# Block transposes on VectorE with moves over DRAM, and keys times weights, in a gated cross-attention block

### What is the reference?

```python
q = einsum('bsh,oh->bso', layernorm(x), Wq)
k = einsum('bsh,oh->bso', ctx, Wk)
v = einsum('bsh,oh->bso', ctx, Wv)
score = where(mask == 0, -99999.0, einsum('bqh,bkh->bqk', q, k))
x = x + tanh(g_xattn) * softmax(score) @ v
xt = layernorm(x)
gate = softmax(xt @ gate_w.T)
t = einsum('nh,erh->ner', xt, lora_U)
x = x + tanh(g_ffn) * (xt @ weight.T + einsum('ne,eor,ner->no', gate, lora_V, t) / 16)
```

### What does the change do?

All eight batches now go through one pattern of steps. The operands of the score product are regrouped: the product of the two weights is multiplied with the context of a batch (`keys`, one chunk of 128 per step, in the step of the batch before), and the score product takes x transposed, straight from its load, with those keys. The values of the coming batch are also made one chunk per step. ctx, keys, values and x have two buffers, by the parity of the batch or tile. The copy of x on GpSimd is gone.

Probabilities and x2 are no longer transposed on TensorE: VectorE transposes 32x32 blocks within each group of 32 partitions, one DMA writes the blocks to DRAM and four DMAs read them back at their places. This is done for every tile, those of the last batch too. The gated LoRA input is still transposed on TensorE. The diff is cut to the steps, the moves and the score product; a line with @block names the engine whose program follows.

```diff
+        def all_steps(engine, step, drain):
...
+            for i in range(NT):
+                step(Batch(0, 0), i)
+            with engine.Fori(0, (B - 4) // 2) as pair:
+                for k in range(2):
+                    for i in range(NT):
+                        step(Batch(pair * 2 + (1 + k), (1 + k) % 2), i)
...
         @block.sync
+            def write_blocks(held, to, done):
+                sp.dma_start(to.rearrange("b p n -> p b n"), held[:, :].rearrange("p (b n) -> p b n", b=NQ)).then_inc(done, DMA)
+
+            def read_blocks(of, raw, done):
+                for q in range(NQ):
+                    sp.dma_start(raw[q * Q:(q + 1) * Q, :].rearrange("i (a n) -> i a n", a=NQ),
+                                 of[q].rearrange("(a i) n -> i a n", a=NQ)).then_inc(done, DMA)
             def step(b, i):
...
+                if t0 is not None:
+                    later = tile(b, i, -2)
+                    if later is not None:
+                        sp.wait_ge(x_t_lo, count(*t0))
+                        load_x_t(*later)
+                    sp.wait_ge(p_blocked, count(*t0))
+                    write_blocks(p_blocks, p_moved, p_written)
+                if t1 is not None:
+                    again = tile(*t1, -NT)
+                    if again is not None:
+                        sp.wait_ge(x2_ready, count(*t1))
+                        sp.wait_ge(ln1_stat, count(*t1))
+                        load_x(*again)
+                if t3 is not None:
+                    sp.wait_ge(out_ready, count(*t3))
+                    sp.dma_start(out[t3[0].index, t3[1] * P:(t3[1] + 1) * P, :], out_sb[:, t3[1] % 2, :]).then_inc(stored[t3[1] % 2], DMA)
+                if t1 is not None:
+                    sp.wait_ge(x2_blocked, count(*t1))
+                    write_blocks(x2_blocks, x2_moved, x2_written)
+                if t0 is not None:
+                    sp.wait_ge(p_written, DMA * count(*t0))
+                    if t1 is not None:
+                        sp.wait_ge(p_t_lo, count(*t1))
+                    read_blocks(p_moved, p_t_raw, p_read)
...
+                if t1 is not None:
+                    sp.wait_ge(x2_written, DMA * count(*t1))
+                    if t2 is not None:
+                        sp.wait_ge(x2_t_lo, count(*t2))
+                    read_blocks(x2_moved, x2_t_raw, x2_read)
...
         @block.tensor
-            def transposes(bank, tiles):
-                for c, ap in enumerate(tiles):
-                    mm = pe.transpose(bank[:, c * P:(c + 1) * P], ap, ident[:, :])
-                return mm
...
+            def score(b, i):
+                t1 = tile(b, i, 1)
+                pe.wait_ge(x_t_lo, count(b, i))
+                if i == 0:
+                    pe.wait_ge(g_lo, count(b, C - 1))
...
+                product(ps_score[:, :], lambda l, c: xs[:, l, c, :], lambda r, c: gs[:, r, c, :]).then_inc(score_mm, 1)
...
             def step(b, i):
...
+                if t0 is not None:
+                    score(*t0)
+                if t1 is not None:
+                    context(*t1)
+                if t3 is not None:
+                    lora(*t3)
                 if t2 is not None:
+                    ffn(*t2)
+                if t0 is not None and not is_last(b):
+                    coming = b.after(1)
+                    if i == 0:
+                        pe.wait_ge(ctx_lo, count(coming, C - 1))
+                    pe.wait_ge(v_lo, count(coming, i) - 1)
+                    values(coming, i, ps_v[:, :])
+                if t2 is not None:
+                    gated_transpose(*t2)
+                if t0 is not None and not is_last(b):
+                    pe.wait_ge(g_lo, count(coming, i) - 1)
+                    keys(coming, i, ps_g[:, :])
...
         @block.scalar
             def step(b, i):
...
                 if t2 is not None:
+                    x2_t_high(*t2)
                 if t0 is not None:
+                    following = tile(b, i, -1)
+                    if following is not None:
+                        x_t_high(*following)
...
                     act.wait_ge(score_max, count(*t0))
...
+                if t0 is not None:
+                    if not is_last(b):
+                        v_high(b.after(1), i)
+                    p_t_high(*t0)
...
+                if t0 is not None and not is_last(b):
+                    g_high(b.after(1), i)
...
         @block.vector
+            def p_block(b, i):
+                before = tile(b, i, 1)
+                dve.wait_ge(exp_done, count(b, i))
+                if before is not None:
+                    wait_apart(dve, p_written, DMA * count(*before))
+                nc.vector.transpose(blocks(p_blocks[:, :]), by_place(prob[:, :])).then_inc(p_blocked, 1)
...
             def step(b, i):
...
+                if t2 is not None:
+                    x2_t_low(*t2)
                 if t0 is not None:
+                    masked(*t0)
+                    if following is not None:
+                        x_t_low(*following)
+                        ln1_statistics(*following)
+                if t1 is not None:
+                    residual(*t1)
+                if t0 is not None:
+                    p_block(*t0)
                 if t3 is not None:
+                    output(*t3)
                 if t1 is not None:
+                    normalized(*t1)
+                    x2_block(*t1)
                 if t2 is not None:
                     gates(*t2)
+                if t0 is not None:
+                    ahead = tile(b, i, -2 * NT)
+                    if ahead is not None:
+                        ctx_low(*ahead)
+                    if not is_last(b):
+                        v_low(b.after(1), i)
+                    p_t_low(*t0)
+                if t2 is not None:
+                    tg_t_low(*t2)
+                if t0 is not None and not is_last(b):
+                    if i == NT - 1:
+                        make_mask(b.after(1))
+                    g_low(b.after(1), i)
```

More of the change, by code:

```diff
@@ L20 @@
 from contextlib import ExitStack
+from dataclasses import dataclass
+from typing import Any
 import concourse.bass as bass
@@ L32 @@
 P = 128
+Q = 32
 MASK_FILL = -99999.0
@@ L35, with after, known @@
 DMA = 16
+@dataclass(frozen=True)
+class Batch:
+    index: Any
+    parity: int
+    def after(self, k):
+        return Batch(self.index + k, (self.parity + k) % 2)
+    @property
+    def known(self):
+        return isinstance(self.index, int)
 def flamingo_block(nc, x, x_t, ctx_t, mask, g_xattn, g_ffn, wq, wk, wv_t, ffn_t, lora_v, out):
@@ L158, in tile @@
         def tile(b, i, back=0):
-            b, i = b + (i - back) // NT, (i - back) % NT
-            if isinstance(b, int) and not 0 <= b < B:
+            b, i = b.after((i - back) // NT), (i - back) % NT
+            if b.known and not 0 <= b.index < B:
                 return None
@@ L165, in count, with is_tile, is_last, by_place @@
         def count(b, i):
[L167 to L213, removed]
+            return b.index * NT + (i + 1)
+        def is_tile(t, b, i):
+            return t is not None and t[0].known and (t[0].index, t[1]) == (b, i)
+        def is_last(b):
+            return b.known and b.index == B - 1
+        def by_place(ap):
+            return ap.rearrange("p (k q n) -> p q k n", k=C, q=NQ)
+        def blocks(ap):
+            return ap.rearrange("p (q k n) -> p q k n", k=C, q=NQ)
+        def moved(raw):
+            return raw.rearrange("p (q k n) -> p q k n", q=NQ, k=C)
+        def chunked(ap):
+            return ap.rearrange("p k (q n) -> p q k n", q=NQ)
         def f32(ap):
@@ L222, in wait_apart @@
             engine.sem_inc(waits_passed, 1)
+        def all_steps(engine, step, drain):
[5 more added lines that the diff above has]
+                        step(Batch(pair * 2 + (1 + k), (1 + k) % 2), i)
+            for b in range(B - 3, B):
+                for i in range(NT):
+                    step(Batch(b, b % 2), i)
+            for i in range(NT, NT + drain):
+                step(Batch(B - 1, (B - 1) % 2), i)
         block = stack.enter_context(nc.Block())
@@ L240, in step @@
-            def step(b, i):
[L241 to L260, removed]
@@ new lines, in _ @@
+            first, second = Batch(0, 0), Batch(1, 1)
+            for c in range(C):
+                sp.dma_start(wk_raw[c], wk[c * P:(c + 1) * P, :]).then_inc(wk_in[c], DMA)
+                sp.dma_start(wq_raw[c], wq[c * P:(c + 1) * P, :]).then_inc(wq_in[c], DMA)
+            load_ctx(first, 0)
+            load_ctx(first, 1)
+            for c in range(C):
+                sp.dma_start(wv_raw[c], wv_t[c * P:(c + 1) * P, :]).then_inc(wv_in[c], DMA)
+            load_x_t(first, 0)
+            load_mask(first)
@@ L275, in _ @@
[L275 to L282, removed]
+            for c in range(2, C):
+                sp.wait_ge(ctx_lo, C + c - 1)
+                load_ctx(second, c)
@@ L283, in _ @@
                 for i in range(NT):
```

(156 more changed lines are left out.)

559 lines of the change are left out of this document (224 added, 335 removed).

### Where does the old version spend its time?

The page is one execution under the profiler, slowest core; times in us unless marked ns, Lnnn a source line. Parts: engine busy times, 40 slices in busy tenths (PEclk is TensorE's granted clock), DMA queues, the critical chain, the costliest instruction groups (busy, mean ns, idle before and its releaser), DMA issues.

```text
span 544.3 us, 7873 instructions
## 1 busy us (share of the span) xinstructions
PE 532.8 (98%) x2832; PEld 465.6 (86%) x2832; DVE 349.8 (64%) x764; ACT 163.7 (30%) x347; POOL 45.1 (8%) x79
## 2 busy tenths in 40 slices
PE   5999999999999999999999999999999999999996
PEld 4877888899888988888888888889988898888895
DVE  6877686378554885458853787528855488545573
ACT  5724322243223232132422242223322323212121
POOL 0200001001010100000010000100101010000000
PEclk9999999999999999999999999999999999999999
DMA  8960001600043100610007000160003400000001
GB/s 298 329 223 1 2 20 38 233 21 31 8 139 131 39 19 0 220 69 19 19 0 270 19 19 19 36 234 19 19 19 118 152 27 30 1 19 20 21 19 59
DMA packets 21998, 40.58 MB, mean 75 GB/s; under 512 B 1888, under 2 KB 2400, under 8 KB 21984
## 3 DMA queue, kind: packets, MB, share of 16 engines
q1 hardware_dynamic: 21984, 40.39, 21.4%
HBM read 32.00 MB, written 8.39 MB: 74 GB/s over the span
## 4 chain that ended last, share of the span: by engine, by line
PE 90%; issue 3%; DVE 2%; DMA 2%; SPq 1%; ACT 1%; POOL 0%; POOLq 0%; DVEq 0%
PE ps_work L347 29%; PE ps_ffn L347 21%; PE ps_ctx L347 16%; PE ps_score L347 15%; PE ps_work L353 6%; PE ps_ffn L437 4%; DMA x_t_raw<-in_x_t 2%; ACT x_t_hl L529 1%; DVE x_t_hl L619 1%; DVE a_hl L619 0%; SPq L264 0%; SPq L263 0%; DVE q_t_hl L619 0%; DVE ffn_hl L619 0%; DVE v_hl L619 0%
## 5 line engine op out<-in xcount | busy, mean ns | idle before, releaser
L347 PE MATMUL ps_ffn<-ffn_hl,x_t_hl 128*128 128x392 f32 (+1 forms) x768 | 122.1, 315 | 1.3 <-DVE x_t_hl L619 1.3
L347 PEld LDWEIGHTS ps_ffn<-ffn_hl,x_t_hl 128*128 128x128 f32 x768 | 116.0, 188 | 1.5 <-DVE x_t_hl L619 1.5
L347 PE MATMUL ps_ctx<-v_hl,p_t_hl 128*128 128x512 f32 x384 | 96.1, 399 | 0.0
L347 PE MATMUL ps_score<-ctx_t_hl,q_t_hl 128*128 128x512 f32 x384 | 92.7, 391 | 0.0
L347 PE MATMUL ps_work<-x_t_hl,a_hl 128*128 128x512 f32 x384 | 88.7, 390 | 0.2 <-DVE q_t_hl L619 0.2
L347 PEld LDWEIGHTS ps_work<-x_t_hl,a_hl 128*128 128x128 f32 x384 | 71.6, 188 | 15.0 <-DVE q_t_hl L619 0.6
L347 PEld LDWEIGHTS ps_score<-ctx_t_hl,q_t_hl 128*128 128x128 f32 x384 | 71.0, 188 | 13.7
L347 PEld LDWEIGHTS ps_ctx<-v_hl,p_t_hl 128*128 128x128 f32 x384 | 69.8, 189 | 14.1 <-DVE p_t_hl L619 0.6
L347 PE MATMUL ps_work<-wv_hl,ctx_t_hl 128*128 128x512 f32 x336 | 77.3, 390 | 0.0
L347 PEld LDWEIGHTS ps_work<-wv_hl,ctx_t_hl 128*128 128x128 f32 x336 | 62.7, 188 | 12.5
L619 DVE TENSOR_TENSOR v_hl<-ps_work,v_hl 128x512 fp32r<-128x512 f32 x28 | 19.4, 692 | 62.6 <-ACT v_hl L529 62.6
(11 more groups left out here) (75 smaller groups left out, 541.4 us busy)
## 6 DMA issues: line engine op xcount, KB each, us to landing
ctx_raw<-in_ctx_t SPq DMA_DIRECT2D x8, 1024.0 KB, 8.0
x_t_raw<-in_x_t SPq DMA_DIRECT2D x8, 1024.0 KB, 5.8
x_in<-in_x SPq DMA_DIRECT2D x32, 256.0 KB, 8.5
out<-out_sb SPq DMA_DIRECT2D x32, 256.0 KB, 2.0
mask_raw<-in_mask SPq DMA_DIRECT2D x8, 256.0 KB, 8.5
x<-in_wq SPq DMA_DIRECT2D x4, 256.0 KB, 4.7
x_res<-in_wk SPq DMA_DIRECT2D x4, 256.0 KB, 4.9
stage<-in_wv_t SPq DMA_DIRECT2D x1, 1024.0 KB, 9.9
```

The source lines that it names most:

```text
L347: mm = pe.matmul(bank, lhs[:, l, c, lhs_cols], rhs[:, r, c, cols], start=(c == 0 and l == r), stop=(c == k_chunks - 1 and l == 1))
```

### How long did it take before?

| | before |
|---|---|
| median of 3 runs | 546.53 us (546.04 to 547.18) |
| span of the profiled execution | 544.3 us, beside times of 546.04 to 547.18 us |
| TensorE busy | 532.8 us (98%), 2832 matmuls |
| VectorE busy | 349.8 us (64%) |
| ScalarE busy | 163.7 us (30%) |
| GpSimd busy | 45.1 us (8%) |
| granted TensorE clock | nine tenths or more of full speed in all 40 slices |
| DMA | 40.58 MB, mean 75 GB/s, 21.4% of 16 engines' time |
| chain that ended last | TensorE 90%, of it transposes 6% |

### Faster or slower?

The kernel now needs 17.8% more time.

| | before | after |
|---|---|---|
| median | 546.5 us (546.04 to 547.18) | 643.29 us (641.9 to 645.59) |
| ratio | | 1.1776 (95% interval 1.175 to 1.1802) |
| span of the profiled execution | 544.3 us | 642.2 us |
| TensorE busy, matmuls | 532.8 us (98%), 2832 | 543.3 us (85%), 2576 |
| VectorE busy | 349.8 us | 391.1 us |

The account below looks back on a forecast made before the run. TensorE was taken to bound the kernel. 28 us off, against 13 (key waits), 10 (full steps), 14 (last batch), 12 (drain) and 7 (start) back: 28 us longer, 574 us, 8 in 10 between 552 and 594; slower 0.86.

Parts of the forecast that it names:

- Eight of nine transposes go: On TensorE, per tile: removing them saves 0.88 us, 28 us over 32 tiles; a full step could fall from 16.2 to 15.3 us.
- x2's trip over DRAM: Two moves before x2's low half and the next masking on VectorE, 2.5 to 3 us each; step at least 15.2 to 16.2 us.
- the full steps gain little: Steps of the full batches: the added latency keeps them from gaining much; 10 us of the saving is given back there.
- The ring: VectorE's order from masking through passes, x2's moves and halves to the next masking: a step lasts at least 15.2 to 16.2 us.
- a landing time: Each DRAM move, with packets of 512 bytes: estimated 2.5 to 3 us, against 2.0 us for a 256 KB store.
- The wait for the last keys: Each batch's first score product waits for the low half of keys just made, behind the mask: 1.5 to 2.5 us, seven times.
- Start and fill: At the kernel's start, the first batch's chunks, keys and fill cost 5 to 8 us, counted as 7 in the sum.
- The last batch: Without values and keys to fill the time, a step rises from 10.75 to about 15.5 us: 14 us over three steps.
- the drain: At the kernel's end, two exposed trips over DRAM for the last tile cost about 12 us more.
- The rival: Whole kernel: moves land in 2 us, keys arrive in time, only the drain costs, 532 us; chance of any faster result 0.12.

### Why the direction was right and the size wrong

The forecast was slower, 574 us in a range of 552 to 594; measured were 643.3 us. The main cause of the outcome is the two round trips over DRAM that stand between VectorE's block transposes and the halves. With both trips left out and everything else kept, the kernel took 557.8 us; they cost 85.5 us of it. (p are the probabilities and x2 the normalized input of the feed-forward; each has a trip per tile.) The whole way, run by run: 546.3 us before; 573.2 with the new grouping of products and all transposes on TensorE (+26.9); 557.8 with block transposes on VectorE and no trips (-15.4); 643.3 with the trips (+85.5).

- **Eight of nine transposes go, 0.88 us per tile, 28 us.** Right in kind, too large. Taking them off TensorE brought 15.4 us over the whole kernel. The six full batches gained 15.4 us (a step fell from 16.2 to 15.5 us) and batch 0 6.6 us, but the start, the last batch and the end lost 5.7 us.
- **x2's trip over DRAM takes 5 to 6 us, so a step can't be shorter than 15.2 to 16.2 us and the full steps gain little.** This is the step that failed. The ring of masking, VectorE's passes, x2's trip, halves and next masking was right, and 5 to 6 us is what the trip takes alone: with p's trip left out it took 5.6 us, the step 15.5 us and the kernel 585.8 us, inside the forecast range. But the forecast let x2's trip run as if p's were not there, and gave p's trip no term before the last tile. With both on one queue x2's write landed in 3.6 us instead of 2.3, and the trip took 7.0 and 7.4 us in two ordinary steps. It took 8.6 us in a step in which the mask's load stood before the reads. The steps came out at 17.2 and 18.8 us, where TensorE alone needs 15.5. Nor did the forecast name the issuing of the reads, 1.73 us in series for four; with eight reads of half the size the kernel took 677.8 us, 34.5 us more for the same bytes. Here a landing time estimated too large (2.5 to 3 us each; with x2's trip alone the write took 2.3 us and a read 2.1) made up for it, which is luck.
- **The wait for the last keys costs 1.5 to 2.5 us, seven times.** True only where the trips are gone: the step into a new batch was 17.8 us against 15.5 without trips, and 18.2 against 16.2 with transposes on TensorE. With the trips the last keys' low half stands on VectorE behind p's low half, so behind p's trip, and the mask, and the step is 20.9 us; with p's trip alone it is 20.4 us. Part of that is clock: the score product behind the wait took 4.60 us at a granted clock of 0.63, and 3.02 us behind the shorter wait without trips. All this made a batch 73.2 us instead of 64.7, 51 us over batches 1 to 6, where the forecast's terms come to about nothing.
- **Start and fill cost 5 to 8 us.** Too small. Start and batch 0 lost 18.6 us, after one batch's values (10.9 us of products), which are made there now and no longer in the last batch, are taken off. The trips hold 14 us of it, since batch 0 took 65.5 us with them and 51.4 without.
- **The last batch (14 us) and the drain (12 us).** Right: 15.6 us with the same correction, and 12.9 us.
- **The rival, in which the moves land in 2 us, TensorE stays full and the kernel takes 532 us.** Even with no trips at all the kernel took 557.8 us, because the regrouping costs 27 us (573.2 against 546.3 us): 11 us in the six full batches, the rest in start, batch 0 and last batch. So in this order of the program no speed of the DMAs would have made the change faster with eight batches. A full batch would have gained a little, 64.1 us against 64.7.

The two trips don't add up: 36.6 us with p's alone, 28.0 us with x2's alone, 85.5 us with both. Alone, each is hidden in the later steps of a batch behind TensorE's 15.5 us; together they are not. What VectorE adds, two block transposes of 0.71 us per tile, is not what costs: without the trips it still does them, and waits for the score product before every masking, 0.94 us in most steps.

Moving x2's halves behind the masking gave only 627.8 us. The trip then held the feed-forward product on TensorE instead (0.77 us per step), and p's trip still held the last keys (22.5 us for the step into a new batch). A round trip that fits nowhere in a step is not cured by its place in one engine's order alone.

The Trainium skill, VectorE: DVE Perf Modes, section The three transpose paths, says that VectorE transposes 32x32 blocks only and not a whole 128x128 tile; its rules advise TensorE for 128x128. This case agrees, in its own numbers: 573.2 us with TensorE, 643.3 us with blocks and moves, the rest of the program the same but for the order of halves and the banks. The Trainium skill's page DMA: Bandwidth & Descriptors, section Anatomy of one DMA, gives about 2.0 us of fixed cost for a DMA issued from GpSimd, most of it the confirmation of the write in its target. No run here splits a landing so; here the write of 256 KB from SyncE's queue landed in 2.3 us alone.

### What carries over to other kernels?

When work is moved off a full engine by way of DRAM, count the whole trip: issue of the write, landing, every issue of the read in series, landing and the copies behind it. Then price it again with the other traffic of the same queue: here one trip took 5.6 us alone and 7.0 to 8.6 us beside a second one. Find the ring it closes, and compare that with the time of a step of the full engine; a ring costs only what it is longer, and here 15.5 us of products met rings of 17 to 19 us. Test it by leaving the trip out before anything else: that run gives the most that a better trip could bring in the same order of the program, and here it was already slower than the kernel before.

### What was not expected of the hardware?

- Issuing a DMA from SyncE's queue took 0.33 to 0.48 us in most cases, whether it carried 32 KB, 64 KB or 256 KB; four reads in series took 1.73 us, eight 3.59 us. Some took longer: 0.57 us for the first of p's reads, and once 2.23 us for a read of x2.
- Landing times on one queue depended on its neighbours: x2's write 2.3 us without p's moves and 3.6 us with them, the output's store 2.0 and 3.3 us. The store was as slow, 3.3 us, with p's moves alone.
- TensorE's granted clock fell while the kernel was on average still 85% busy. After 2.84 us in which it stood before the gated transpose, the stretch behind had a mean granted clock of 0.64, part of it at the lower level of 1.2 GHz, and twelve matmuls took 4.59 us instead of 3.02. The score product behind them ended only 0.34 us after the trip's low half, and the step was as long as the next one at full clock.
